# Decoder layer with 4-bit FFN weights: sums of rows written in the transposes' column order, three pairs of batches to a plain chunk, one more chunk with seven products

### What is the reference?

```python
def _dequant(qweight, scales, qzeros, g_idx):
    shifts = jnp.arange(PACK, dtype=jnp.uint32) * BITS
    qw = qweight.astype(jnp.uint32)
    w = (qw[:, None, :] >> shifts[None, :, None] & MAXQ).reshape(-1, qweight.shape[1])
    qz = qzeros.astype(jnp.uint32)
    z = ((qz[:, :, None] >> shifts[None, None, :] & MAXQ) + 1).reshape(qzeros.shape[0], -1)
    s = scales[g_idx]
    return (w.astype(scales.dtype) - z[g_idx].astype(scales.dtype)) * s
...
xf = x.reshape(-1, x.shape[-1])          # 1792 x 1024
h = jax.nn.silu(xf @ Wg) * (xf @ Wu)     # 1024 -> 2752
out = h @ Wd                             # 2752 -> 1024
...
x = _layernorm(x + _L0_attn_ref(...))
x = _layernorm(x + _L0_xattn_ref(...))
x = _layernorm(x + _L0_ffn_ref(...))
```

### What was edited?

NP becomes 3, so that chunk 3 is mixed and written out ahead of the loop. The 8 pairs of row sums now fall three to a plain chunk (3, 3, 2), one after each of the first three quarters. POOL writes the sums into buffers of their own (tsum) in the column order that the transposes want, so ACT and DVE read and write them contiguously; before, POOL summed in place and ACT and DVE reordered. One tsum buffer lies in the space of weight sums and one in that of the mixed chunks' scratch, so POOL waits for the low part of the pair before, and the first weight sums wait for all pairs. The masks of the next up and down weights are taken on DVE ahead of the low parts. A pair's batches are loaded as soon as the sums of the pair before are made, the first ahead of the last batch's store.

```diff
@@ -63,7 +63,7 @@
     XF = 256.0
-    NP = 4
+    NP = 3
     NF = NT // 2
     OPS = 7
     QZ = GU * FF // 8 // 64
...
@@ -208,6 +208,8 @@
         at_f = at_rest + SUMS
         wgu = [None, None]
         wgu[0] = carve(at_f, [4 * OPS, 2, P], F16)
+
+        at_spare = at_f + 8 * D
         at_f += OPS * 8 * P * 2
         wf32 = carve(at_f, [OPS * HALF], F32)
...
@@ -229,10 +229,12 @@
         g_b, g_c, g_d = [carve(at_f + (3 + i) * TG * 4, [TG], F32) for i in range(3)]
         g_act = g_a[0]
         up_c = wf32[:, D:D + TG]
-        assert at_f + 6 * TG * 4 <= ARENA
+        assert at_f + 6 * TG * 4 <= ARENA and at_f + 2 * TG * 4 <= ARENA - 4 * D
         at_pair = at_tab + 28 * P + 2 * D
         xab = [carve(at_pair + i * 4 * D, [D], F32) for i in range(2)]
+
+        tsum = [wf32[:, 4 * HALF:4 * HALF + D], carve(ARENA - 4 * D, [D], F32)]
         xabp = [carve(at_spare, [2, D], F16), carve(at_pair + 8 * D, [2, D], F16)]
         assert at_pair + 12 * D <= at_rest
...
@@ -418,6 +420,13 @@
             return [bk[(2 * s + 3 * b + k) % 4][:, 0:TG] for k in range(4)]
+        NPAIR = NB // 2
+
+        def pair(i, k):
+
+
+            return [3 * i + k] if i < NP and 3 * i + k < NPAIR else []
+
         MIXED_ORDER = (2, 0, 3, 1)
...
@@ -992,33 +1001,35 @@
                 hidden_f32(i, t, up_c if is_last(i) else bk[2 + t % 2][:, 0:TG], g_act)
                 hidden_lo(i, t)
-            def sum_lo(p, i):
-
-                dve.wait_ge(s_th, TH0 + 2 * p + 2 - i)
-                dve.scalar_tensor_tensor(xabp[i][0:S, 1, :].rearrange("p (c q) -> p c q", c=KC),
-                                         xab[i][0:S, :].rearrange("p (q c) -> p c q", c=KC), XF,
-                                         xabp[i][0:S, 0, :].rearrange("p (c q) -> p c q", c=KC),
-                                         ALU.mult, ALU.subtract).then_inc(s_tl, 1)
+            def sum_lo(p):
+
+                for i in (1, 0):
+                    dve.wait_ge(s_th, TH0 + 2 * p + 2 - i)
+                    dve.scalar_tensor_tensor(xabp[i][0:S, 1, :], tsum[i][0:S, :], XF, xabp[i][0:S, 0, :],
+                                             ALU.mult, ALU.subtract).then_inc(s_tl, 1)
             def chunk(i, s, e, more):
                 q = 3 * i + 2
-                if 1 <= i < NP:
-                    for k in (1, 0):
-                        sum_lo(2 * i - 1, k)
                 hidden(i, 0)
                 if more:
                     dequant(q, 0, 1 - s, e + s)
+                    masked(q + 1, 1, 1 - s, e + s)
+                for p in pair(i, 0):
+                    sum_lo(p)
                 hidden(i, 1)
                 if more:
-                    masked(q + 1, 1, 1 - s, e + s)
                     scaled(q + 1, 1, s_cmb if mixed(i + 1) else None)
-                    if mixed(i + 1):
-                        weight_sums(q + 1, i + 1)
-                    for k in (1, 0):
-                        sum_lo(2 * i, k)
+                    masked(down_no(i), 2, s, i)
+                for p in pair(i, 1):
+                    sum_lo(p)
+                if more and mixed(i + 1):
+                    dve.wait_ge(s_tl, TL0 + 2 * NPAIR)
+                    weight_sums(q + 1, i + 1)
                 hidden(i, 2)
                 if not is_last(i):
-                    dequant(down_no(i), 2, s, i)
+                    scaled(down_no(i), 2)
+                for p in pair(i, 2):
+                    sum_lo(p)
                 hidden(i, 3)
                 if is_last(i):
                     dequant(down_no(i), 2, s, i)
...
@@ -1102,9 +1113,8 @@
             normalise(NB - 1, (NB - 1) % 2)
             for i in range(NP):
                 chunk(i, i % 2, i // 2, True)
-            for k in (1, 0):
-                sum_lo(2 * NP - 1, k)
-            with dve.Fori(NP // 2, NI // 2 - 1) as e:
+            mixed_chunk(NP, NP % 2, NP // 2)
+            with dve.Fori((NP + 1) // 2, NI // 2 - 1) as e:
                 for s in range(2):
                     mixed_chunk(2 * e + s, s, e)
             mixed_chunk(NI - 2, 0, NI // 2 - 1)
...
@@ -1278,20 +1288,29 @@
                 (one1, one2), (two1, two2) = [
                     [x[0:S, :].rearrange("p (q c) -> p q c", c=KC)[:, :, h * KC // 2:(h + 1) * KC // 2] for h in range(2)]
                     for x in xab]
+                three, one, minus_four, two = [tsum[k][0:S, h * HALF:(h + 1) * HALF].rearrange("p (c q) -> p q c", q=P)
+                                               for k, h in ((1, 1), (1, 0), (0, 1), (0, 0))]
                 pool.wait_ge(s_tx, TX0 + 32 * (p + 1))
-                pool.tensor_tensor(two2, two2, two1, ALU.subtract).then_inc(s_tb, 1)
-                pool.tensor_tensor(two1, two1, one1, ALU.subtract).then_inc(s_tb, 1)
-                pool.wait_ge(s_tb, TB0 + 4 * p + 2)
-                pool.tensor_tensor(one1, two2, one1, ALU.add).then_inc(s_tb, 1)
+
+                pool.wait_ge(s_tl, TL0 + 2 * p)
+                pool.tensor_tensor(three, two2, two1, ALU.subtract).then_inc(s_tb, 1)
+                pool.tensor_tensor(one, two1, one1, ALU.subtract).then_inc(s_tb, 1)
+                pool.wait_ge(s_tb, TB0 + 4 * p + 1)
+                pool.tensor_tensor(two, three, one1, ALU.add).then_inc(s_tb, 1)
                 pool.wait_ge(s_tb, TB0 + 4 * p + 3)
-                pool.tensor_tensor(one2, one2, one1, ALU.subtract).then_inc(s_tb, 1)
+                pool.tensor_tensor(minus_four, one2, two, ALU.subtract).then_inc(s_tb, 1)
             def chunk(i, s, more):
+                for p in pair(i, 0):
+                    row_sums(p)
                 if more:
-                    row_sums(2 * i)
                     low_part(3 * i + 2, 1 - s, 0)
+                for p in pair(i, 1):
+                    row_sums(p)
+                if more:
                     low_part(3 * i + 3, 1 - s, 1, mixed(i + 1))
-                    row_sums(2 * i + 1)
+                for p in pair(i, 2):
+                    row_sums(p)
                 if is_last(i):
                     low_part_of_last(down_no(i))
                 else:
...
@@ -1508,14 +1528,13 @@
                     act.activation(up_c[0:n, :], bk[t % 2][P - n:P, 0:TG], ACT.Identity).then_inc(s_uo, 1)
                 hidden_hi(i, t)
-            def sum_hi(p, i):
-
-                act.wait_ge(s_tb, TB0 + 4 * p + 4 - 2 * i)
-                if p:
-                    act.wait_ge(s_tt[i], TT0 + 16 * p)
-                act.activation(xabp[i][0:S, 0, :].rearrange("p (c q) -> p c q", c=KC),
-                               xab[i][0:S, :].rearrange("p (q c) -> p c q", c=KC), ACT.Identity,
-                               scale=XF).then_inc(s_th, 1)
+            def sum_hi(p):
+
+                for i in (1, 0):
+                    act.wait_ge(s_tb, TB0 + 4 * p + 4 - 2 * i)
+                    if p:
+                        act.wait_ge(s_tt[i], TT0 + 16 * p)
+                    act.activation(xabp[i][0:S, 0, :], tsum[i][0:S, :], ACT.Identity, scale=XF).then_inc(s_th, 1)
             def high_sums(q, s):
...
@@ -1528,23 +1547,23 @@
                 hidden(i, 0)
                 if more:
                     high_part(q, 1 - s, 0)
+                for p in pair(i, 0):
+                    sum_hi(p)
                 hidden(i, 1)
-                if more:
-                    for k in (1, 0):
-                        sum_hi(2 * i, k)
-                    if mixed(i + 1):
-                        high_sums(q + 1, 1 - s)
-                    else:
-                        high_part(q + 1, 1 - s, 1)
+                if more and not mixed(i + 1):
+                    high_part(q + 1, 1 - s, 1)
+                for p in pair(i, 1):
+                    sum_hi(p)
+                if more and mixed(i + 1):
+                    high_sums(q + 1, 1 - s)
                 hidden(i, 2)
                 if not is_last(i):
                     high_part(down_no(i), s, 2, i // 2 if i > 1 else None)
+                for p in pair(i, 2):
+                    sum_hi(p)
                 hidden(i, 3)
                 if is_last(i):
                     high_part(down_no(i), s, 2, i // 2)
-                else:
-                    for k in (1, 0):
-                        sum_hi(2 * i + 1, k)
             def first_copied(i, v, b, bank):
...
@@ -1928,7 +1948,8 @@
             pe.wait_ge(s_hf, 4 * NP + 2)
             for i in range(2):
                 pe.wait_ge(s_tt[i], TT0 + 4 * NB)
-            with pe.Fori(NP // 2, NI // 2 - 1) as e:
+            mixed_chunk(NP, NP % 2, NP // 2)
+            with pe.Fori((NP + 1) // 2, NI // 2 - 1) as e:
                 for s in range(2):
                     mixed_chunk(2 * e + s, s, e)
             mixed_chunk(NI - 2, 0, NI // 2 - 1)
...
@@ -2224,16 +2245,22 @@
             def load_pair(p):
-                if p:
-                    sp.wait_ge(s_tl, TL0 + 2 * p)
+                sp.wait_ge(s_tb, TB0 + 4 * p)
                 for i in range(2):
```

(52 more changed lines are left out.)

### What does the profiler show before the change?

How to read it: one execution, slowest core, us unless ns; L and a number is a source line. 1 busy time by engine, 2 the same in 40 slices (tenths; PEclk the granted TensorE clock), 3 DMA queues, 4 the chain that set the end, 5 groups by cost and what they waited for, 6 DMA issues and landing times.

```text
span 1866.9 us, 26666 instructions
## 1 busy us (share of the span) xinstructions
PE 1752.7 (94%) x9784; PEld 985.8 (53%) x9784; DVE 1094.8 (59%) x1656; ACT 510.9 (27%) x734; POOL 498.9 (27%) x326
## 2 busy tenths in 40 slices
PE   5998899898899969998999999999999899999998
PEld 3666644496787834443444444444445344444443
DVE  7788550666788855788777778777785111011011
ACT  3222210344555533443322323323232100000000
POOL 0222378233333323545232322323222000000000
PEclk8999999999999989999999999999999999999999
DMA  9342561599999963766223131231312922122120
GB/s 314 107 129 79 156 203 34 121 215 235 227 238 232 248 136 87 152 157 146 49 69 73 47 94 47 64 77 47 94 45 61 332 106 105 54 105 102 56 105 22
DMA packets 335590, 231.89 MB, mean 124 GB/s; under 512 B 288224, under 2 KB 302624, under 8 KB 333348
## 3 DMA queue, kind: packets, MB, share of 16 engines
q1 hardware_dynamic: 329284, 227.85, 47.4%
q10 hardware_dynamic: 6240, 3.15, 0.6%
HBM read 122.93 MB, written 60.83 MB: 98 GB/s over the span
## 4 chain that ended last, share of the span: by engine, by line
PE 40%; issue 28%; DVE 12%; DMA 8%; SPq 6%; POOL 4%; ACT 2%; DVEq 0%; POOLq 0%; ACTq 0%
PE psum L1611 39%; SPq L2126 4%; DMA arena<-arena 4%; DMA arena<-x_scratch 2%; DMA arena<-in_x 2%; DVE arena L794 1%; POOL small L1140 1%; DVE arena L998 1%; DVE arena L960 1%; POOL arena L1149 1%; DVE arena L984 1%; DVE arena L965 1%; DVE arena L963 1%; DMA x_parts_scratch<-arena 1%; PE psum L1822 1%
## 5 line engine op out<-in xcount | busy, mean ns | idle before, releaser
L1611 PE MATMUL psum<-arena 128*128 128x448 f16 (+5 forms) x7176 | 1285.5, 340 | 54.9 <-DMA arena<-arena 26.1
L1611 PEld LDWEIGHTS psum<-arena 128*128 128x128 f16 (+2 forms) x7176 | 757.6, 110 | 563.9 <-issue 104.1
L1950 PE MATMUL psum<-arena 128*128 128x512 f16 x1820 | 395.0, 380 | 4.7 <-DMA arena<-h_scratch 2.5
L1950 PEld LDWEIGHTS psum<-arena 128*128 128x128 f16 x1820 | 178.1, 98 | 221.7 <-DMA arena<-down_weights_scratch 4.0
L1254 POOL TENSOR_TENSOR arena<-arena 128x1024 f16<-128x1024 f32 (+1 forms) x60 | 152.6, 2556 | 403.7 <-ACT arena L1476 403.7
L1122 DVE SCALAR_TENSOR_TENSOR arena<-psum,small,arena 128x512 f32<-128x512 f32 x28 | 20.9, 751 | 331.8 <-PE psum L1950 331.8
L1140 POOL TENSOR_TENSOR small<-small 112x1 f32<-112x1 f32 (+1 forms) x46 | 50.8, 1105 | 499.9 <-DVE small L455 499.9
L1490 ACT ACTIVATE arena<-arena,small 128x448 f32<-128x448 f32 x68 | 45.5, 668 | 205.8 <-DVE arena L1050 142.4
L1476 ACT ACTIVATE arena<-arena 128x1024 f16<-128x1024 f32 (+1 forms) x60 | 68.8, 1172 | 118.7 <-DVE arena L946 91.9
L1214 POOL TENSOR_TENSOR arena<-arena 128x224 f16<-128x224 f32 x64 | 55.6, 869 | 127.9 <-ACT arena L1394 127.8
L984 DVE TENSOR_TENSOR arena<-arena 128x448 f16<-128x448 f32 (+1 forms) x88 | 59.9, 681 | 36.8 <-ACT arena L1499 36.8
(11 more groups left out here) (213 smaller groups left out, 1238.3 us busy)
## 6 DMA issues: line engine op xcount, KB each, us to landing
h_scratch<-arena SPq DMA_DIRECT2D x84, 224.0 KB, 2.9
arena<-h_scratch SPq DMA_DIRECT2D x13, 1376.0 KB, 6.0
arena<-in_ctx SPq DMA_DIRECT2D x32, 512.0 KB, 5.4
arena<-in_x SPq DMA_DIRECT2D x32, 448.0 KB, 5.6
x_scratch<-arena SPq DMA_DIRECT2D x32, 448.0 KB, 3.8
arena<-x_scratch SPq DMA_DIRECT2D x32, 448.0 KB, 4.6
arena<-in_L_ffn_down_qweight SPq DMA_DIRECT2D x21, 512.0 KB
down_weights_scratch<-arena SPq DMA_DIRECT2D x20, 512.0 KB, 3.7
```

The costliest lines, as they stand in the source:

```text
L1611: mm = pe.matmul(out, a, r, start=(k == 0), stop=(k == len(pairs) - 1))
L1950: mm = pe.matmul(bk[2 * s + c], ht[s][:, i, a, :], weights_of(i, w, c), start=(i == 0 and (w, a) == PASSES[0]), stop=(i == NI - 1 and (w, ...
```

### What were the times without the change?

| quantity | value |
|---|---|
| time, median of 3 runs | 1861.61 us (1861.44 to 1863.37) |
| profiled execution, its time | 1868.58 us |
| profiled execution, its span | 1866.9 us |
| PE busy | 1752.7 us (94%) |
| DVE busy | 1094.8 us (59%) |
| ACT busy | 510.9 us (27%) |
| POOL busy | 498.9 us (27%) |
| mean granted TensorE clock | 0.978 |

### What did the forecast say?

PE was taken to set the time in plain chunks, standing only where DVE is late. Gains of 4.5 us (mixed chunk) and 12.3 us (7.4 + 3.4 + 1.5) sum to 16.8, less 2 us: 1847 us, range 1841 to 1857.

### Did it help?

The edit hardly moved the run time (-0.4%).

| | before | changed |
|---|---|---|
| time, median | 1861.53 us | 1855.95 us |
| lowest to highest of 6 runs | 1854.47 to 1865.27 | 1850.39 to 1858.80 |
| ratio | 1 | 0.996, 95% interval 0.9941 to 0.998 |
| span of the profiled execution | 1866.9 us | 1857.1 us |
| PE busy | 1752.7 us, x9784 | 1741.5 us, x9760 |

The change made the kernel faster by 0.2 to 0.6%, 5.6 us by the medians. The forecast was 14.6 us.

The account below looks back on a forecast made before the run.

Parts of the forecast that it names:

- One more chunk with seven products, 4.5 us: FFN chunk that turns mixed: takes 33.40 us instead of a plain chunk's 37.90, a gain of 4.5 us.
- The waits of 3.74 us (chunk 1) and 3.62 us (last plain chunk) go: PE's waits for DVE in chunks 1 and 3 vanish, with masks and gathers' readers ahead of low parts: 7.4 us.
- 2 us taken off for a late last pair: Deduction from the summed gain of 16.8 us, because the last pair of row sums now holds back the weight sums.
- A low part falls from 3.24 to 1.28 us: On DVE, contiguous instead of scattered order; a plain chunk's DVE time goes from 29.71 to 24.4 us with six low parts.
- About 1.7 us of slow matmuls behind each long wait: Behind the two waits expected to go, slow PE matmuls go too: about 1.7 us twice, 3.4 us.
- 2 of the 3.47 us stay at the first mixed chunk: PE's wait there keeps about 2 us, since the last silu and product must follow the last matmul; 1.5 us won.
- DMA does not bind: In a plain chunk with three pairs, DMA's share is 31.5 us with the rest, inside 37.9 us.
- POOL as the way to the other side: If scattered writes take twice as long, twelve sums fill POOL to 36 us of a chunk: 1867 us; slower: 0.08.

### Why was the prediction half right?

The time lay in the forecast range (1855.95 in 1841 to 1857 us), 1 us from its upper end, and the mechanism of the gain was right only in part: the gain was 5.6 us instead of 14.6. The main cause is a wait that the change itself brought. TensorE (PE) stood 9.39 us in the last plain chunk, for sums of weights that VectorE (DVE) could not make before it was through with the last pair of row sums. The forecast had left 2 us for that; that the time still fell in the range owes more to the range's width than to this step. "The stage" below is the stretch from the FFN's first matmul to the gather behind the first product of chunk 4, 172.15 us before and 166.65 us changed. Point by point:

- **One more chunk with seven products, 4.5 us: held.** PE loses 24 matmuls. A quiet plain chunk took 37.8 us and a quiet mixed one 33.4, a difference of 4.4 us.
- **The waits of 3.74 us (chunk 1) and 3.62 us (last plain chunk) go: this is the step that failed.** The first fell to 2.9 us in all, spread over three places; with the same instructions in chunk 1, other executions waited between nothing and 1.2 us there. The second, at the gather of down's weights in the last plain chunk, grew to 9.39 us, and the 48 matmuls behind it took 11.03 us instead of 9.25. That is the main cause of the small gain. The last plain chunk ahead of the mixed ones has to make weight sums beside its dequantising, and the change puts the last pair of row sums into its second quarter and makes the weight sums wait for it. Two ways to free it were measured. With four plain chunks, so that the chunk with the weight sums has no pair, the gather waited for nothing, and the kernel took 0.9928 of the time before instead of 0.996, in spite of 24 matmuls more; the stage was 159.35 us. With three plain chunks and all of the last pair's work behind the weight sums and hidden rows 3 (the last quarter of the hidden layer's rows), it took 0.9918, and the stage was 159.26 us. The intervals of these ratios overlap or just meet the changed kernel's; it is the traces that show where the time went.
- **2 us taken off for a late last pair: the right mechanism, mis-sized.** I named the hold on the weight sums and priced it at 2 us without following it through the engines. In the trace the last pair goes through GpSimd's (POOL's) four sums (806.4 to 813.4 us), two high parts and two low parts one after the other, and DVE, free at 808.3, starts the weight sums at 815.74: 7.4 us late. Moving all of the last pair's work away brought 5.6 us from the second product of the last plain chunk to the gather of chunk 4 (71.2 us against 76.8). Letting only the gather go ahead brought nothing there (76.5 us), since hidden rows 3 were held by the same chain and PE stood 10.55 us one quarter later. Giving the pair a buffer of its own and letting its high and low parts follow a quarter later brought nothing either (77.1 us): POOL's sums then ran beside the weight sums, which took 6.3 us instead of 2.6.
- **A low part falls from 3.24 to 1.28 us: the direction held, the price and its reason did not.** It fell to 1.95 us. I read the 3.24 us as the cost of the scattered order. Undisturbed low parts took 1.21 us in order and 1.99 us scattered, so the order is 0.8 us of it; the rest was POOL working beside DVE: 3.92 us for two with POOL idle for the first 2.6 us, 7.61 us with POOL busy. With the order alone undone, in the kernel with four plain chunks, the stage grew by 1.85 us and the ratio from 0.9928 to 0.9954, with overlapping intervals. An average over operations in company cannot be priced by an average of operations elsewhere.
- **About 1.7 us of slow matmuls behind each long wait: held in size.** Behind the wait of 9.39 us, 48 matmuls took 11.03 us, 1.8 more; behind the two waits that were to go they had taken 10.58 and 10.94 us, 1.3 and 1.7 more. As one long wait stayed, only part of the 3.4 us was won.
- **2 of the 3.47 us stay at the first mixed chunk: too careful.** 0.78 us stayed. DVE had scaled down's weights by 826.9 us, before PE ended its matmuls at 830.5; in the kernel before it was the other way round, 868.96 against 868.24 us. With four plain chunks and no wait at the gather it was 1.07 us.
- **DMA does not bind: held for PE, not for the chain.** Its share of chunk 2 was 0.67, and no wait of PE in this stage names a DMA. In chunk 1 the share was 0.89 of 40.96 us, 36 us where I had added up 31.5. And POOL waited for the loads of the pairs: for the last one 5.23 us, about 3 of them with the sum buffers already free, in the chain that held the weight sums. I had looked at the share and not at when one load lands.
- **POOL as the way to the other side did not come:** it was busy 21.66 us of chunk 2, not 36. My 1.1 us for a sum was too low from the start: I had subtracted a mixed chunk's busy time, though POOL's other work differs between the two kinds of chunk. In the trace a sum took 1.43 us before and 1.62 us after on average (45.7 and 51.9 us for 32). POOL mattered in another way, by its place in the chain and by slowing DVE.

The sum of the measured parts, in the stage: 4.4 us of matmuls won (37.84 - 33.43), 2.1 us of waits lost (11.1 to 13.2, of which 0.15 us in the first mixed chunk), 2.7 us won where fewer matmuls run slow behind waits (4.9 to 2.2), 0.5 us in the first product: 5.5 us.

### What carries over to other kernels?

When work is packed into fewer stages, follow the stage that already has an extra duty, here the last plain chunk with its weight sums, engine by engine from the last item on, its loads included; the busy shares (DVE 25.9 of 37.9 us) say nothing of it. A wait that only moves when its semaphore is loosened was not the cause but its first station, as when the freed gather's 9.39 us came back as 10.55 us one quarter later: look one station further before taking time off for it. And before pricing an operation by its mean, look at what ran beside it.

### What did the runs show of the hardware?

**VectorE and GpSimd slow each other in a pattern by operands.** Weight sums on 128x512 f32, both inputs in SBUF, took 0.68 us alone and 1.76 to 1.99 us while GpSimd added in SBUF. GpSimd's own second to fourth additions on 112x512 took 1.28, 1.51 and 1.51 us with VectorE mostly idle, and 1.82, 1.96 and 1.84 us beside the weight sums. In the kernel before, the mask on 128x1024 (inputs in SBUF) took 2.29 us at 769.60 us beside GpSimd and 1.22 us alone; the next two operations, whose second input is in PSUM, took 1.22 us each with GpSimd at work. One operation on integers with a single input of full size was hit as well: 0.75 us at 822.77 us, 2.61 us at 863.76 us beside GpSimd. The Trainium skill, page "SBUF — State Buffer", section "SBUF: two separate sides", says that a VectorE operation with two SBUF inputs and a GpSimd operation that reads SBUF exclude each other for the whole instruction: the one that starts first holds the other back. The traces agree for the operations with two SBUF inputs: the weight sums went from 0.68 to 1.99 us, and those with an input in PSUM stayed at 1.22 us.

**The clock.** The windows of the changed kernel at the wait of 9.39 us (us; PE, PEld, DVE, ACT, POOL busy; granted clock as a share of 2.4 GHz; DMA):

```profile
809.10:814.00 4.90, 0.01 (x1) 0.00 (x0) 1.42 (x1) 1.67 (x2) 4.18 (x3) 0.88 0.57 124
814.00:821.00 7.00, 2.49 (x9) 0.80 (x10) 3.81 (x5) 3.05 (x4) 0.10 (x1) 0.50 0.59 112
821.00:824.00 3.00, 3.00 (x12) 1.34 (x11) 1.78 (x2) 0.92 (x2) 3.00 (x2) 0.65 0.00 0
824.00:830.50 6.50, 6.50 (x35) 3.14 (x33) 2.83 (x3) 1.58 (x2) 4.60 (x2) 1.00 0.00 0
```

PE stood from 809.1 to 818.5 us. The clock fell to its lower level, 0.50 or 1.2 GHz, while PE stood, stayed there when PE went on, and was at 1.00 again from 824 us. The 48 matmuls took 1.8 us more for it. The cost did not grow with the wait: behind waits of 3.12, 3.62, 3.74, 6.46 and 9.39 us, 48 matmuls took 2.4, 1.7, 1.3, 1.4 and 1.8 us more than their usual 9.25 us, one execution each. After waits of 0.3 to 1.3 us in chunk 1 they took 9.25 us.
